# Order of stores and read-backs in the openings of two attentions, and another order of the query features on the partitions

**Profile.** The page is one execution under the profiler, slowest core; times in us unless marked ns, Lnnn a source line. Parts: engine busy times, 40 slices in busy tenths (PEclk is TensorE's granted clock), DMA queues, the critical chain, the costliest instruction groups (busy, mean ns, idle before and its releaser), DMA issues. The chain is left out here.

```text
span 1440.0 us, 26150 instructions
## 1 busy us (share of the span) xinstructions
PE 1235.9 (86%) x7165; PEld 893.8 (62%) x7189; DVE 976.1 (68%) x3671; ACT 723.0 (50%) x1313; POOL 528.2 (37%) x546
## 2 busy tenths in 40 slices
PE   5759999998339999999999632699999959999998
PEld 3324555544338888888888421345555549999997
DVE  6468888825864555555555263788887279999995
ACT  4447887864702332333232252588888733434342
POOL 5345345320234455554444421314443313232322
PEclk9979999998779999999999755699999989999998
DMA  7754665108522333333233367434431000000000
GB/s 221 151 169 114 170 168 115 47 3 274 201 67 45 51 51 51 48 50 49 51 51 51 74 159 177 112 89 110 99 92 38 2 1 16 19 16 19 17 18 19
DMA packets 101579, 117.78 MB, mean 82 GB/s; under 512 B 23492, under 2 KB 85868, under 8 KB 101100
## 3 DMA queue, kind: packets, MB, share of 16 engines
q1 hardware_dynamic: 84480, 96.07, 24.7%
q0 software_dynamic: 13824, 18.88, 8.0%
q10 hardware_dynamic: 3180, 1.68, 0.6%
HBM read 78.42 MB, written 37.39 MB: 80 GB/s over the span
## 5 line engine op out<-in xcount | busy, mean ns | idle before, releaser
L1118 DVE CUSTOM_DVE_ANT_0 a_PS<-a_PS,a_raw 128x154 f32<-128x154 f32 x1024 | 292.0, 351 | 70.7 <-PE a_PS L825 69.0
L1085 ACT ACTIVATE a_E<-a_PS 128x512 f32<-128x512 f32 x320 | 188.8, 592 | 47.7 <-PE a_PS L860 23.3
L825 PEld LDWEIGHTS a_PS<-a_K,a_QS 96*128 96x128 bf16 x1024 | 83.9, 102 | 151.2 <-DVE a_rmax L1118 85.4
L1763 POOL DMA_INDIRECT acc_dram<-e_y,e_row_out x72 | 114.3, 1587 | 171.0 <-DVE e_y L1887 161.6
L825 PE MATMUL a_PS<-a_K,a_QS 96*128 96x154 bf16 x1024 | 141.0, 245 | 27.4 <-DVE a_rmax L1118 25.7
L1118 DVE DVE_READ_ACCUMULATOR2_ANT a_rmax<- 128x1 f32 x1024 | 145.2, 142 | 0.0
L1824 PE MATMUL e_yp<-m_W,e_hidT 128*128 x576 | 136.4, 380 | 0.8 <-ACT e_hidT L1859 0.8
L1824 PEld LDWEIGHTS e_yp<-m_W,e_hidT 128*128 128x128 f32 x576 | 104.0, 190 | 12.3 <-issue 1.2
L1805 PE MATMUL e_h<-m_W1high,e_xgT 128*128 x288 | 109.8, 422 | 1.0 <-DVE e_xgT L1873 1.0
L1859 ACT ACTIVATE e_hidT<-e_ht 128x512 f32<-128x512 f32 x72 | 43.1, 598 | 129.0 <-PE e_ht L1815 129.0
L1805 PE MATMUL e_h<-m_W2high,e_xgT 128*128 x288 | 102.7, 398 | 2.7 <-DVE m_W2low L1867 2.7
(11 more groups left out here) (282 smaller groups left out, 2873.9 us busy)
## 6 DMA issues: line engine op xcount, KB each, us to landing
query_parts<-a_parts SPq DMA_DIRECT2D x96, 128.0 KB
a_QS<-query_parts SPq DMA_DIRECT2D x48, 192.0 KB, 3.0
a_QS<-query_parts SPq DMA_DIRECT2D x48, 128.0 KB, 3.1
a_raw<-in_mask SPq DMA_DIRECT2D x14, 308.0 KB, 4.1
X<-in_x SPq DMA_DIRECT2D x4, 1024.0 KB, 11.3
W<-in_w1T SPq DMA_DIRECT2D x8, 512.0 KB, 5.7
acc_dram<-X SPq DMA_DIRECT2D x1, 4096.0 KB, 14.6
m_W<-in_w2T SPq DMA_DIRECT2D x8, 512.0 KB, 10.5
```

The lines of the kernel that those rows point to most:

```text
L825: mm = e.matmul(S1[:, v % 2, i * SK:(i + 1) * SK], QS[0:ROWS, k, h, t * P:(t + 1) * P], K[0:ROWS, b % 2, h, :], start=(i == 0), stop=True, ...
L1085: e.activation(E[:, g % 2, j + 1, :], S2[:, G % 3, :], ACT.Exp).then_inc(exp_done, 1)
L1118: mx = e.tensor_tensor_reduce(s, s, M1[:, k, t, :], 1.0, -3e38, ALU.add, ALU.max, rmax[:, k, t, h:h + 1])
L1763: e.indirect_dma_start(out=acc_dram, out_offset=bass.IndirectOffsetOnAxis(ap=row_out[:, k, :], axis=0), in_=y[:, k, :], in_offset=None, co ...
```

**Starting point.**

- median of three runs: 1445.88 us
- profiled execution: time, span: 1441.78 us, 1440.0 us
- TensorE, VectorE, ScalarE, GpSimd busy: 86%, 68%, 50%, 37% of the span
- mean granted clock of TensorE: 0.924
- store of one part and half of a block: 128.0 KB, 48 of them for each attention
- opening's read-back (line 595), issue to landing: median 10.3 us, 7.6 to 12.1
- first opening: granted clock in 40 to 60, 60 to 80, 80 to 100 us: 0.99, 0.67, 0.91
- second opening: granted clock from 840 to 920 us: 0.50
- first exponential of the body (line 1085): 108.26 us and 923.71 us

**Task.**

```python
# attention of layer 0; layer 1 is the same without the projections of q, k and v,
# with a float mask, and with a relu behind the output product
x_n = layernorm(x)
Q = (x_n @ w_q.T + b_q).reshape(B, Sq, 16, 16).transpose(0, 2, 1, 3)
K = (ctx @ w_k.T + b_k).reshape(B, Sk, 16, 16).transpose(0, 2, 1, 3)
V = (ctx @ w_v.T + b_v).reshape(B, Sk, 16, 16).transpose(0, 2, 1, 3)
scores = einsum('bhqd,bhkd->bhqk', Q, K) / sqrt(16)
scores = where(mask[:, None] == 0, -1e30, scores)
context = einsum('bhqk,bhkd->bhqd', softmax(scores), V)
x = x + context.transpose(0, 2, 1, 3).reshape(B, Sq, 256) @ w_o.T + b_o
x = x + moe(layernorm(x))                 # 8 experts, 2 of them for each token
x = x + attention_of_layer_1(layernorm(x))
x = x + fp4_feed_forward(layernorm(x))
```

**Patch.** In the SyncE queue of both attentions the stores of block 1 are issued ahead of the wait for block 0's stores and its read-back, and the stores of blocks 2 and 3 ahead of block 1's read-back. The load of the output weights moves behind the stores of the last block, and the load of the second mask behind the stores of block 5. The 128 features of a half lie on the partitions with the feature within the head outermost and the head innermost, which is the order of `query_parts` in memory, where they had the head outermost. For that, layer 0 puts the columns of the query weights into the new order once (two copies of VectorE), and its bias is loaded in that order; layer 1 writes the normalised values in that order (ScalarE, through rearranged patterns).

```diff
     def load_weights(e, wqT, bq):
-        e.dma_start(wq[:], wqT.rearrange("(c p) t -> p c t", p=P)).then_inc(w_loaded, 16)
-        e.dma_start(bqs[:], bq).then_inc(w_loaded, 16)
+        e.dma_start(wq_in[:], wqT.rearrange("(c p) t -> p c t", p=P)).then_inc(w_loaded, 16)
+        e.dma_start(bqs[:], bq.rearrange("(h d) m -> d h m", d=DK)).then_inc(w_loaded, 16)
+
+    def order_weights(e):
+        e.wait_ge(w_loaded, 32)
+        for m in range(KC):
+            e.tensor_copy(wq[:, :, m * P:(m + 1) * P].rearrange("p c (d h) -> p c d h", d=DK),
+                          wq_in[:, :, m * P:(m + 1) * P].rearrange("p c (h d) -> p c d h", d=DK)).then_inc(w_ordered, 1)
 
     def store(e, n):
         e.wait_ge(part2, n + 1)
         for m in range(KC):
             for c in range(3):
-                e.dma_start(query_parts[n, c, :, m * 8:(m + 1) * 8, :].rearrange("d h t -> h d t"),
-                            parts[:, n % 2, c, m, :]).then_inc(stored[n % 2], 16)
+                e.dma_start(query_parts[n, c, :, m * HM:(m + 1) * HM, :], parts[:, n % 2, c, m, :]
+                            ).then_inc(stored[n % 2], 16)
...
-            e.activation(xn[:, n % 2, t, :], X[:, T, :], ACT.Identity, bias=shift[:, T:T + 1],
+            normalised, x = xn[:, n % 2, t, :], X[:, T, :]
+            if not projected:
+                normalised = normalised.rearrange("p (c d h) -> p c h d", c=KC, d=DK)
+                x = x.rearrange("p (c h d) -> p c h d", c=KC, d=DK)
+            e.activation(normalised, x, ACT.Identity, bias=shift[:, T:T + 1],
                          scale=rstd[:, T:T + 1]).then_inc(xn_ready, 1)
...
-                e.wait_ge(w_loaded, 32)
+                e.wait_ge(w_ordered, KC)
...
-            q_store(e, 0)
+            for n in range(2):
+                q_store(e, n)
             q_wait_stored(e, 0)
             load_first_queries(e, 0)
-            q_store(e, 1)
+            for n in range(2, 4):
+                q_store(e, n)
             q_wait_stored(e, 1)
             load_first_queries(e, 1)
-            q_store(e, 2)
+            q_store(e, 4)
             load_mask1(e, 1, 1)
-            load_output_weights()
-            q_store(e, 3)
-            load_mask2(e, 0, 1)
             if with_keys:
                 store_values(e)
-            q_store(e, 4)
+            q_store(e, 5)
+            load_mask2(e, 0, 1)
             if with_keys:
                 e.wait_ge(v_clear, 3)
                 e.wait_ge(values_stored, 16 * 2 * B)
                 load_values(e, 0)
-            for n in range(5, NB):
+            for n in range(6, NB):
                 q_store(e, n)
+            load_output_weights()
...
             q_measure(e, 0)
             q_norms(e, 0)
+            if projected:
+                q_order_weights(e)
             if with_keys:
                 take_keys(e)
```

More of the change, by code:

```diff
@@ L332, in make_queries @@
 def make_queries(nc, tag, at, parts_from, room, sb, sem, PS, X, stats, ident, query_parts, projected):
+    HM = P // DK
+    assert HM * KC == H
     free = [at]
@@ L347, in make_queries @@
     if projected:
-        xnT, wq = put("xnT", [P, 2, KC, BLK]), sb("wq", [P, KC, D])
+        xnT, wq, wq_in = put("xnT", [P, 2, KC, BLK]), sb("wq", [P, KC, D]), put("wq_in", [P, KC, D])
         bqs = sb("bq", [P, KC])
+        free[0] -= KC * D * 4
     free[0] = max(free[0], parts_from)
@@ L357, in make_queries @@
     (measured, w_loaded, xn_ready, tp_ready, xnT_ready, qp_ready, part0,
-     rest_ready, part1, part2) = (sem(n) for n in (
+     rest_ready, part1, part2, w_ordered) = (sem(n) for n in (
          "measured", "wq_loaded", "xn_ready", "tp_ready", "xnT_ready", "qp_ready", "part0", "rest_ready", "part1",
-         "part2"))
+         "part2", "wq_ordered"))
     stored = [sem(f"stored{k}") for k in range(2)]
     def load_weights(e, wqT, bq):
-        e.dma_start(wq[:], wqT.rearrange("(c p) t -> p c t", p=P)).then_inc(w_loaded, 16)
-        e.dma_start(bqs[:], bq).then_inc(w_loaded, 16)
+        e.dma_start(wq_in[:], wqT.rearrange("(c p) t -> p c t", p=P)).then_inc(w_loaded, 16)
[5 more added lines that the diff above has]
+                          wq_in[:, :, m * P:(m + 1) * P].rearrange("p c (h d) -> p c d h", d=DK)).then_inc(w_ordered, 1)
     def store(e, n):
@@ L464, in third_part @@
                         ALU.subtract).then_inc(part2, 1)
-    return load_weights, store, wait_stored, measure, norms, normalise, turn, context, project, first_part, remainder, second_part, \
+    return load_weights, order_weights, store, wait_stored, measure, norms, normalise, turn, context, project, first_part, remainder, second_part, \
         third_part, wait_parts, ln_scalar, x_loaded, xnT_ready, rest_ready
@@ L522, in attention @@
         projected, with_keys = projection is not None, key_inputs is not None
-        (q_weights, q_store, q_wait_stored, q_measure, q_norms, q_normalise, q_turn, q_context, q_project, q_first_part,
+        (q_weights, q_order_weights, q_store, q_wait_stored, q_measure, q_norms, q_normalise, q_turn, q_context, q_project, q_first_part,
          q_remainder, q_second_part, q_third_part, q_wait_parts, q_ln_scalar, x_loaded, q_turned, q_rest) = make_queries(
```

**Forecast.** Both openings were taken as bounded by a chain of ScalarE's waits for stores behind read-backs, 41.26 us in all. Gains of 18 and 11 us less 6 given back made 23 us: 1423 us predicted, 8 chances in 10 for 1411 to 1434.

**Effect.** Change in run time: -1.1%.

The changed kernel took 1427.45 us (median of four runs, 1423.52 to 1431.1) against 1446.58 us for the kernel before: a ratio of 0.989 with a 95% interval of 0.9867 to 0.9912, that is 15.9 us faster (12.7 to 19.2). Gains in this text are worked out from such ratios; the two medians themselves lie 19.1 us apart. The profiled execution has a span of 1427.4 us, 12.6 us under that of before.

What follows compares the result with a forecast made beforehand.

Steps and rivals of the forecast that it cites:

- the first wait would go: ScalarE before block 3, both openings: the wait for block 1's stores shrinks to about 1 us; 18 us gained.
- about 5 us of wait stay before block 4: ScalarE, each opening: block 2's stores still stand behind block 0's read-back; 11 us gained of 21.5.
- the 59 to 61 us: First opening: block 0's read-back, issued some 5 us later, lands about 10 us after that, near 59 to 61.
- the two waits of the forecast: ScalarE before blocks 3 and 4: about 1 and 5 us stay in each opening; 18 and 11 us gained in all.
- the row maxima of block 0's scores: VectorE, each opening: these ran inside the old wait and now push its remainder by about 2 to 3 us.
- the layout was counted as nothing: Stores of the query parts: the other layout stores the same bytes in rows of 1 KB; no gain counted.
- the read-back of block 1 has two blocks of work over it and should cost nothing: SyncE queue, both openings: block 1's read-back goes behind more stores, covered by two blocks of work; no cost.
- The order's term: SyncE queue, both openings: shorter waits before blocks 3 and 4, less what is given back: 18 + 11 - 6 = 23 us.
- The rival that came in part: TensorE waits for block 0's late read-back; the clock falls in the first opening, stays low: near 1455 us; slower overall 0.04.

**Why the prediction was right in its time and wrong in two of its terms.**

The median, 1427.45 us, lies 4.5 us above the predicted 1423 and inside the range of 1411 to 1434. But the forecast gain of 23 us is above the measured 15.9 us (12.7 to 19.2). The sum gave all of it to the queue's order and none to the layout. The order by itself gave 11.6 us, which is 11 us less than its term; the layout, counted as nothing, gave 10.7 us by itself and 4.3 us on top of the order. That the time came out near the forecast is in part luck: the two errors have opposite signs.

**The main cause.** ScalarE writes each block's first part into one of two buffers and waits for the stores of the block two before; those stores had stood in the queue behind a read-back of 1.5 MB. The queue's order shortened these waits: with the new order alone the kernel gained 11.6 us (ratio 0.992, 0.9889 to 0.995). The layout shortens the same waits in another way, by quicker stores: with the layout alone it gained 10.7 us (ratio 0.9926, 0.9903 to 0.995). Together they gained 15.9 us (ratio 0.989, 0.9867 to 0.9912), less than their sum, since both shorten the same waits, and since one moved load cost about 4 us. What the layout adds once the order is there is not clear of the noise: 4.3 us by the ratios, whose intervals overlap, and 1.6 us by the lengths of the two openings (15.2 us less than before with both, 13.6 with the order alone). An opening is taken here from a square root of its layer norm on ScalarE to the first exponential of the attention's body, in one profiled execution. The order also moved the output weights and a second mask behind later stores; what that gave was not measured by itself.

**Right: ScalarE waited for stores that stood behind read-backs, and the first wait would go.** The forecast left about 1 us of the wait before block 3 in each opening. It had been 8.97 and 10.82 us, was 0.96 and 1.76 us with the new order alone, and with the layout too nothing that a transfer releases. With the stores of blocks 2 and 3 put back behind the second read-back, the wait before block 4 grew to 13.40 and 16.41 us, and the kernel took 1439.41 us, more than the 1436.3 us of the layout with the old order. A swap at one place only pays if the next block's stores do not inherit the wait.

**Nearly right: about 5 us of wait stay before block 4.** They were 6.05 and 7.71 us, where they had been 10.37 and 11.10. In the first opening the releaser changed: TensorE's early score products, which stand ahead of block 4's projection, waited 5.59 us for the read-back and went at 60.13 us, inside the 59 to 61 us that was forecast for its landing. (The forecast's own terms, an issue near 48 us and 10 us to land, add up to 58; it took 12.4 us from 47.69.) By block 4 the first opening had gained 10.2 us (64.61 less 26.39 against 74.36 less 25.93), where the two waits of the forecast give 13.3 us before anything is given back. At block 5 it was 8.0 us: 2.3 us went in between, where the forecast had put 2 to 3 us for the row maxima of block 0's scores. No run shows that they are the cause.

**Wrong: the layout was counted as nothing, because it stores the same bytes in rows of 1 KB.** Bytes and rows are the same, but the outermost dimension of the pattern on the memory side went from 8 heads to 16 features. In the kernel before, the share of busy DMA engines was 0.51 to 0.56 while stores ran alone; with the layout it was 0.72, and the queue moved the same 96.07 MB in 768 packets more, 8 for each of the 96 stores. Block 0's stores were done 5.58 us after their first issue and not 6.85, and from a read-back to the end of the wait for the stores behind it took 13.80 us and not 15.95. A third layout, with 16 outermost but rows as far apart in memory as before, gained 13.7 us by itself (0.9905, 0.9875 to 0.9935) and showed a share of 0.74 and the same 768 packets, so it is the outermost dimension and not the order of the addresses.
The Trainium skill, "DMA: Bandwidth & Descriptors", section "Why a DMA increments its semaphore by 16 and not by 1", states the rule: a copy uses the largest number of engines up to 16 that divides the slowest dimension of both its patterns. By that rule it is 8 with 8 heads and 128 partitions, and 16 with 16 features, and the traces agree, with shares of 0.51 to 0.56 and of 0.72 to 0.74.

**Wrong: the read-back of block 1 has two blocks of work over it and should cost nothing.** That looked at stores only. The load of the second block's mask had moved from behind the stores of block 2 to behind those of block 4, from 63.98 to 77.06 us; it landed at about 82 us, GpSimd waited 8.83 us for it ahead of the third part of block 5, and block 7's first part waited 6.95 us for block 5's stores. Of the first opening's gain, 8.4 us were left at block 6, 4.1 at block 7 and 5.1 at the first exponential. With that one load issued ahead of the second read-back, the kernel took 1423.93 us (0.9847, 0.9815 to 0.9879) and the first opening was 4.1 us shorter, 9.2 us less than before. The order's term, 23 us, was thus too large chiefly in the first opening, where the order alone gave 3.0 us; in the second, where the third parts on GpSimd do not wait for a mask, it gave 10.6 us.

**Left out: the strided writes of layer 1.** ScalarE's normalisation writes its values 32 bytes apart with the change. Its first eight instructions in the second opening, before and after:

```profile
837.32 4.04 ACT L392 ACTIVATE a_xn<-X,a_ln_shift,a_ln_rstd 128x256 f32<-128x256 f32 x8 [1.39 <-DVE a_ln_shift L211]
```

```profile
831.95 5.07 ACT L406 ACTIVATE a_xn<-X,a_ln_shift,a_ln_rstd 128x256 f32<-128x256 f32 x8 [1.39 <-DVE a_ln_shift L211]
```

Block 0's first part in the second opening came 10.5 us behind the layer norm's square root and not 9.1. That is 1.4 us on the path. With runs of 8 neighbouring values, in the third layout, the eight instructions took 4.04 us again and block 0 came 9.1 us behind.

**Given back behind the opening.** The second body began 15.5 us earlier in the profiled run (908.25 against 923.71), but its last transposed context on ScalarE came only 13.1 us earlier (1141.90 against 1155.03). The rows of busy time, of before and then of after, tell of the clock (the last three numbers are the granted clock of TensorE, the share of busy DMA engines and GB/s):

```profile
924.00:928.00 4.00, 3.44 (x19) 2.02 (x18) 3.04 (x21) 3.06 (x6) 0.00 (x0) 0.67 0.87 123
```

```profile
912.00:916.00 4.00, 3.78 (x19) 2.20 (x19) 3.11 (x23) 2.64 (x6) 0.43 (x2) 0.50 0.99 184
916.00:920.00 4.00, 4.00 (x22) 1.43 (x21) 2.47 (x17) 2.13 (x4) 0.89 (x4) 0.79 0.30 76
```

Both bodies start at 1.2 GHz. Read from these means, the clock went up to 2.4 GHz at about 926.6 us in the kernel before, 3 us into the body, and at about 917.7 us after the change, 9 us into it. The traces of all the kernels say that the 2.3 us go with this. From the first exponential to the last transposed context the second body took:

| kernel | body at 1.2 GHz | length of the body |
|---|---|---|
| before | 3.0 us | 231.3 us |
| new order alone | 3.7 us | 231.3 us |
| layout alone | 7.8 us | 232.9 us |
| the change | 9.4 us | 233.7 us |
| stores behind the second read-back | 3.1 us | 231.3 us |
| mask ahead of the second read-back | 3.7 us | 231.3 us |
| third layout | 2.7 us | 231.2 us |

The kernel with the mask ahead has the layout and the stores of the change and does not lose the time, so neither the layout nor the order makes the body longer by itself. What sets the moment at which the clock comes back is not shown. In the first attention the body took 217.68 us before and 219.33 after, with 2.6 and 8.5 us of it at 1.2 GHz. So the two bodies gave back 1.65 and 2.33 us, 4.0 of the 15.2 us that the openings had gained in the profiled execution.

**The rival that came in part.** Falling behind through a clock that drops in the first opening and stays low behind it was given 1455 us. The clock did drop at about 91.6 us, when TensorE had done nothing since 88.1 us, and came back at about 112.1 us; in the kernel before it had dropped at about 100.6 and come back at 110.9. Its low time from 52 to 120 us is 27.3 us in both, as the kernel before also had it low from 73.3 to 83.6 us, where the change did not. What was moved is where it lies: 8.5 us of it now fall into the body, which took 1.65 us longer, and the first body still began 4.6 us earlier.

**What to carry to other kernels.**

In a queue that serves stores and loads, list for every wait what stands ahead of the transfer that ends it, and move all of the loads with that list in hand: a store put ahead of a read-back gains little if the next store or a mask ends up behind it. Read the outermost dimension of both sides of every transfer: with 8 there, these stores showed a share of busy DMA engines near one half while they ran alone, and a layout that brought 16 outermost was by itself worth about as much as the better order. Two improvements of one wait are not to be summed: here 11.6 and 10.7 us made 15.9.

**What the runs showed of the hardware that was not expected.**

- A store of 128 rows of 1 KB keeps about half of the DMA engines busy when the outermost dimension on the memory side is 8 (share 0.51 to 0.56, 161 to 181 GB/s) and more when it is 16 (0.72 to 0.74, 198 to 206 GB/s). With 8 outermost each store is also 8 packets fewer on the queue (84480 against 85248 in all, with 96 stores). By themselves six such stores gain 1.3 us (6.85 to 5.58), behind a read-back 2.2 us (15.95 to 13.80).
- ScalarE, writing 128x256 float32 values with neighbours in the pattern 32 bytes apart, took 0.63 us an instruction (5.07 / 8) against 0.51 (4.04 / 8) in runs of 8 neighbours or in order. The Trainium skill, "SBUF — State Buffer", section "SBUF: two separate sides", tells of 16-byte lines and a penalty for each access that goes to a new one; the trace agrees in that steps of 32 bytes cost 0.13 us and runs of 32 bytes nothing.
- The clock of TensorE stayed at 1.2 GHz for 2.7 to 3.7 us of the second body in five kernels and for 7.8 and 9.4 us in two, though the body's instructions are the same. The body took 231.2 to 231.3 us in the five, and 232.9 and 233.7 us in the two.
